# Moving rows of the two convolutions and of the build's one-hots begin at multiples of 16 bytes

### What is the reference?

```python
def _ngcf_conv(x, W1, W2, src, dst, n_nodes):
    ones = jnp.ones(src.shape[0], dtype=x.dtype)
    deg_out = jnp.clip(jax.ops.segment_sum(ones, src, num_segments=n_nodes), 1.0)
    deg_in = jnp.clip(jax.ops.segment_sum(ones, dst, num_segments=n_nodes), 1.0)
    norm = jax.lax.rsqrt(deg_out[src] * deg_in[dst])
    h_src = x[src]
    h_dst = x[dst]
    msg = (h_src @ W1 + h_src * h_dst @ W2) * norm[:, None]
    agg = jax.ops.segment_sum(msg, dst, num_segments=n_nodes)
    return x @ W1 + agg
...
h = jnp.maximum(_layernorm(x, axis=-1), 0.0)
h = _ngcf_conv(h, W1_1, W2_1, src, dst, n)
h = jax.nn.relu(h)
h = _ngcf_conv(h, W1_2, W2_2, src, dst, n)
return x + h
```

### What does the change do?

`parts0` has rows 136 elements (272 bytes) apart in place of 130 (260 bytes), `parts1` 128 elements (256 bytes) in place of 130, and `hots` 56 elements (112 bytes) in place of 49 (98 bytes). What is read and written of each row is the same.

```diff
-PITCH = 130
+PITCH0 = 136
+PITCH1 = 128
+HPITCH = 56
...
-    hots = sb("hots", [128, HOT_RING, USTEPS, Q - 1], FP16)
+    hots = sb("hots", [128, HOT_RING, USTEPS, HPITCH], FP16)
...
-    parts1 = late[:, 0:BLOCKS * PITCH].rearrange("p (q c) -> p q c", c=PITCH)
+    parts1 = late[:, 0:BLOCKS * PITCH1].rearrange("p (q c) -> p q c", c=PITCH1)
...
-    parts0 = los_flat[:, 0:BLOCKS * PITCH].bitcast(FP16).rearrange("p (q c) -> p q c", c=PITCH)
+    parts0 = los_flat[:, 0:BLOCKS * PITCH0].bitcast(FP16).rearrange("p (q c) -> p q c", c=PITCH0)
...
-                    pairs = hots[:, u % HOT_RING, step].bitcast(FP8E5).rearrange("e (v k) -> e k v", k=2)
+                    pairs = hots[:, u % HOT_RING, step, 0:BLOCKS].bitcast(FP8E5).rearrange("e (v k) -> e k v", k=2)
...
-                step = ((u1 - u) * USTEPS + k1 - k) * BLOCKS
-                nc.scalar.activation(bass.AP(to.tensor, to.offset, [to.ap[0], [step, 2], [STEPS * BLOCKS, 8], [1, BLOCKS]]),
+                step = ((u1 - u) * USTEPS + k1 - k) * HPITCH
+                nc.scalar.activation(bass.AP(to.tensor, to.offset, [to.ap[0], [step, 2], [STEPS * HPITCH, 8], [1, BLOCKS]]),
```

### Where does the old version spend its time?

The page is one execution under the profiler, slowest core; times in us unless marked ns, Lnnn a source line. Parts: engine busy times, 40 slices in busy tenths (PEclk is TensorE's granted clock), DMA queues, the critical chain, the costliest instruction groups (busy, mean ns, idle before and its releaser), DMA issues.

```text
span 500.1 us, 19935 instructions
## 1 busy us (share of the span) xinstructions
PE 480.7 (96%) x8037; PEld 453.2 (91%) x8037; DVE 424.5 (85%) x1081; ACT 250.2 (50%) x701; POOL 152.6 (31%) x380
## 2 busy tenths in 40 slices
PE   5789999999999999999999999999999999999996
PEld 5678888888888898999999999999999999999996
DVE  6989899999999959878787877877888888888885
ACT  1399899999999975433333333333111111111111
POOL 3532333234436400444444444442111111111110
PEclk9999999999999999999999999999999999999999
DMA  2329213130202000011111111110000200010010
GB/s 70 95 56 150 71 27 77 28 73 21 71 12 57 3 3 7 3 25 23 24 24 24 24 24 24 23 24 3 3 3 3 45 3 3 3 44 3 3 28 20
DMA packets 38008, 15.31 MB, mean 31 GB/s; under 512 B 34240, under 2 KB 36592, under 8 KB 37917
## 3 DMA queue, kind: packets, MB, share of 16 engines
q1 hardware_dynamic: 36527, 11.88, 12.0%
q0 software_dynamic: 672, 2.01, 1.4%
q10 hardware_dynamic: 718, 0.16, 0.2%
HBM read 6.28 MB, written 4.19 MB: 21 GB/s over the span
## 4 chain that ended last, share of the span: by engine, by line
PE 84%; DMA 5%; DVE 4%; ACT 4%; issue 2%; DVEq 0%; SPq 0%; ACTq 0%
PE diff L1137 30%; PE slab L1044 20%; PE iota_bank L1137 16%; PE diff L1026 9%; DMA work<-mixed 4%; ACT hots L1188 3%; PE diff L1097 2%; PE diff L1093 1%; DMA los<-in_dst_dram 1%; PE diff L995 1%; PE diff L1106 1%; PE turn_t L1073 1%; PE slab L1073 1%; PE diff L1134 1%; PE slab L1137 1%
## 5 line engine op out<-in xcount | busy, mean ns | idle before, releaser
L758 DVE TENSOR_TENSOR los<-mixed,iota_bank 128x5120 bf16<-128x5120 bf16 x49 | 137.9, 2817 | 6.9 <-PE slab L1044 5.4
L1044 PEld LDWEIGHTS slab<-hots,los 128*128 128x128 bf16 x2352 | 119.6, 98 | 13.8 <-issue 0.7
L1044 PE MATMUL slab<-hots,los 128*128 128x98 fp8e5 x2352 | 125.5, 208 | 0.6 <-issue 0.6
L1188 ACT ACTIVATE hots<-diff 128x784 f16<-128x784 f32 x147 | 118.3, 849 | 5.0 <-PE diff L1026 4.7
L1137 PE MATMUL diff<-late,mixed 128*128 128x128 f16 x1567 | 101.3, 219 | 0.0
L1137 PEld LDWEIGHTS diff<-late,mixed 128*128 128x128 fp8e4 x1567 | 95.8, 98 | 0.5
L632 POOL TENSOR_TENSOR work<-work,h 128x64 f32<-128x64 f32 x97 | 31.3, 323 | 212.4 <-DVE work L893 212.4
L1137 PE MATMUL diff<-los,mixed 128*128 128x129 f16 x1470 | 92.4, 220 | 0.0
L1137 PEld LDWEIGHTS diff<-los,mixed 128*128 128x128 fp8e4 x1470 | 87.0, 97 | 0.0
L1026 PE MATMUL diff<-select,mixed 80*128 80x392 f16 x294 | 66.0, 329 | 3.7 <-ACT hots L1188 3.6
L804 DVE TENSOR_SCALAR mixed<-words 128x400 int32<-128x400 int32 x192 | 63.9, 372 | 0.0
(11 more groups left out here) (196 smaller groups left out, 537.0 us busy)
## 6 DMA issues: line engine op xcount, KB each, us to landing
x_sb<-in_x_dram SPq DMA_DIRECT2D x4, 384.0 KB
rows_table<-rows SPq DMA_DIRECT2D x6, 252.0 KB, 2.7
mixed<-rows_table SPq DMA_DIRECT2D x18, 84.0 KB, 2.9
out_dram<-x_sb SPq DMA_DIRECT2D x8, 128.0 KB
los<-in_dst_dram SPq DMA_DIRECT2D x1, 750.0 KB
p_table<-p_rows_sb SPq DMA_DIRECT2D x24, 28.0 KB
work<-mixed SPq DMA_TRANSPOSE x40, 2.3
p_table<-p_rows_sb SPq DMA_DIRECT2D x24, 7.0 KB
```

Source lines behind the costliest of these rows:

```text
L758: nc.vector.tensor_tensor(out=los[:, b % LOS_RING].rearrange("e s (v t) -> e s v t", t=2), in0=key, in1=val, op=ALU.is_equal).then_inc(los ...
L1044: ins = nc.tensor.matmul(to, los[:, u // 2 % LOS_RING, u % 2 * ULOWS + low], pairs, start=(step == 0), stop=(step == USTEPS - 1), skip_gro ...
L1188: nc.scalar.activation(bass.AP(to.tensor, to.offset, [to.ap[0], [step, 2], [STEPS * BLOCKS, 8], [1, BLOCKS]]), diff[m % 2][:, :, 0:HALF].r ...
```

### What were the times without the change?

| | before |
|---|---|
| time, median of 3 runs | 504.19 us (503.28 to 504.68) |
| span of the profiled execution | 500.1 us |
| PE busy | 480.7 us (96%) |
| DVE busy | 424.5 us (85%) |
| ACT busy | 250.2 us (50%) |
| POOL busy | 152.6 us (31%) |
| L1044, 98 columns fp8, x2352 | 125.5 us busy, 208 ns mean |
| L1137, 128 columns fp16 (second convolution), x1567 and x784 | 101.3 and 51.7 us busy, 219 ns mean |
| L1137, 129 columns fp16 (first convolution), x1470 and x735 | 92.4 and 47.7 us busy, 220 ns mean |
| chain that ended last | PE 84%, DMA 5%, DVE 4%, ACT 4%, issue 2% |

### Faster or slower?

New time over old: 0.9857, so faster.

The changed kernel took 495.97 us (492.67 to 498.94, 4 runs) against 503.74 us (500.93 to 504.68, 4 runs) for the one before: ratio 0.9857, interval 0.9811 to 0.9903. Measured again later beside 15 runs of the kernel before, it took 497.03 us (7 runs) against 500.62 us: ratio 0.9914, interval 0.9883 to 0.9945. By these ratios the gain is 7.2 and 4.3 us. The second figure rests on more runs; the two differ mostly because the first four runs of the kernel before were slower (503.74 us) than its later ones (500.62 us).

What follows compares the result with a forecast made beforehand. TensorE was taken to set the time in nearly the whole kernel, at full granted clock. Gains of 2.8 (second convolution), 1.8 (first) and 1.0 us (build) made 504.2 - 5.6, about 498.6 us, range 490.5 to 503.8.

Steps and rivals of the forecast that it cites:

- all three terms: Gains forecast from aligned rows: 2.8 us in the second convolution, 1.8 us in the first, 1.0 us in the build.
- That a matmul pays when its row begins off a multiple of 16 bytes: All three stages: a matmul takes less time when its moving row begins at a multiple of 16 bytes.
- Comparing with the warm-up's 55.8 ns: Warm-up matmuls, 128 columns from one unshifting row, as the rate against which 57.0, 58.3 and 47.0 ns show an excess.
- the prediction's 0.417 ns for a column: Column cost at this clock, giving 56.2 ns for the first convolution and 43.3 ns for the build.
- the whole excess: If all excess over the warm-up's rate were misalignment: 2.8 us second convolution, 5.0 us first, 8.7 us build.
- The second convolution, forecast 2.8 us: Its 256 bytes touch 17 pieces from three of four starts before, 16 after; VectorE has 22 us of slack: 2.8 us.
- The first convolution, forecast 1.8 us: The 129th column touches one more 16-byte piece at either pitch, so a third of 5.0 us is taken: 1.8 us.
- The build, forecast 1.0 us because ScalarE and VectorE stand behind TensorE: Build: seven pieces from any even start; ScalarE (122.22 of 130 us) and VectorE (120.42) would soon hold TensorE: 1.0 us.
- The way to the slower side: Second convolution: excess is fp8 weights, no gain; 256-byte rows collide with writes, 0.8 ns on 2400 matmuls, 506.1 us; slower 0.08.
- That the writes to the moved rows cost the same: Writes to the moved rows keep their sizes and cost the same.

### Why was the prediction right, and which steps were not?

The prediction said 498.6 us, 5.6 us less than before, in a range of 490.5 to 503.8. The measured 495.97 us lies in it, and so does 497.03 us of the second measurement. The sum came out near the truth partly by luck. It held the shorter matmuls to be worth 2.8 us in the second convolution, 1.8 in the first and 1.0 in the build, where they gave back 2.5, 4.0 and 4.1 us, 10.6 in all; waits for DMAs, which the prediction did not name, took part of this back, and by the two ratios 4.3 and 7.2 us were left. The reason under all three terms, the start of a row at a multiple of 16, was wrong.

**The main cause.** TensorE read rows that lay nearly end to end. Where a row began in the 16-byte piece of memory in which the row just read had ended, the matmul that read it took about 2.3 ns longer than one at the new distances. In the kernel before, three of four rows of the first convolution shared such a piece and took 59.1 to 59.4 ns from start to start, and the fourth 55.9 ns; at the new distances every row takes 56.7 ns. The new distances (272, 256, 112 bytes) end every row in a piece of its own, and the mean interval fell from 58.3 to 56.7 ns, from 56.9 to 55.8 ns and in the build from 46.8 to 45.0 ns. TensorE is busy for 96% of the span, so shorter matmuls become time wherever nothing else is waited for.

**That a matmul pays when its row begins off a multiple of 16 bytes: wrong.** Three measurements show it. In the second convolution before the change, row 1 of every four begins 4 bytes off and took 55.2 ns, like row 0. With the new distances and all rows 4 bytes off, the first convolution kept 56.7 ns and the build 45.0 ns, while the second convolution, whose 256-byte rows then share a piece with the row before, went to 58.3 ns. And with the old layout and only the order of the rows changed, so that successive matmuls read rows far apart, the convolutions' intervals fell to 56.8 and 56.0 ns and the kernel took 497.25 against 500.62 us. Alignment helped here because it keeps rows from sharing a piece. The size of 16 bytes is read from which rows pay in the trace of before: of rows 260 bytes apart one in four shares no piece of 16 bytes and is the quickest in the first convolution (55.9 against 59.1 to 59.4 ns), and of rows 98 bytes apart one in eight (44.3 against 46.7 to 47.3 ns). The number of pieces that a row touches shows no cost of its own: in the first convolution a row touches 17 pieces in the old layout and in the new, at 58.3 and 56.7 ns, and in the second, row 1 touches 17 pieces and row 0 touches 16, at 55.2 ns each.

**Comparing with the warm-up's 55.8 ns: right for 128 columns, too low for the others.** The warm-up matmuls, 128 columns of one row read again and again, started 55.8 ns apart, and the second convolution went exactly there with the same fp8 weights, so the weights were not what made it slow. Other matmuls of the kernel before show the prediction's 0.417 ns for a column, to 0.001 ns. Two of their timeline rows:

```profile
20.49 0.83 PE L1026 MATMUL diff<-select,mixed 80*128 80x392 f16 x4
...
257.32 0.28 PE L1093 MATMUL diff<-w_parts,work 128*128 128x64 f16 x4
```

In all such groups of four that began at a granted clock of 1.00, the last two of the three intervals are 165 ns at 392 columns (82 of 84 intervals) and 28.5 ns on average at 64 columns, which makes 136.5 ns over 328 columns, 0.416 ns a column. With 0.417 ns a column from 55.8 ns on, the prediction promised 56.2 ns for the 129 columns of the first convolution and 43.3 ns for the 98 of the build. They stopped at 56.7 and 45.0 ns with every row aligned, 0.9 ns for the 129th column and 10.8 ns less for 30 columns fewer (0.36 ns a column), so that of the 5.0 and 8.7 us that the prediction gave as the whole excess only 4.0 and 4.1 us could be had this way. What holds them there was not tried.

**The second convolution, forecast 2.8 us: near.** Its matmuls gave back 2.5 us. With its rows alone moved the kernel took 499.54 against 501.31 us, ratio 0.9946, and the stage took 153.4 us in each of three profiled executions with the new aligned rows and 155.6 us in each of three with the old rows in their old order. So 2.2 us reach the time.

**The first convolution, forecast 1.8 us: close to what reached the time, by luck.** The argument was that the 129th column touches one more piece at either distance, so that only a third of the excess would go. In fact 1.65 of 2.1 ns went, 4.0 us over 2401 matmuls. Of these, about 2.2 us reached the stage: it took 150.1 us on average in four profiled executions with the new rows, and 152.3 us in three with the old ones in their old order. Waits for the sums that a DMA transposes before TensorE weighs them went from 2.5 to 3.6 us on average, which accounts for 1.1 us of the rest. With these rows alone moved, the kernel took 499.56 against 501.31 us, an interval (0.995 to 1.0009) that leaves no room for the full 4 us.

**The build, forecast 1.0 us because ScalarE and VectorE stand behind TensorE: little gain was right, the engine named was wrong.** Its 2352 matmuls gave back 1.75 ns each, 4.1 us. With the build's rows alone moved the kernel took 502.03 against 501.31 us: nothing reached the time. In the four profiled executions with the new one-hot rows TensorE waited 0.7 to 5.2 us (3.4 on average) for a tile's edge rows brought by DMA, and in the four with the old ones 0 to 1.4 us (0.9). Waits for ScalarE did not grow. In three of the four with the new rows one such wait, of 1.9 to 2.2 us, was also followed by 3.4 us of a granted clock of 0.50, during which 23 or 24 build matmuls stood 83 to 84 ns apart in place of 45, some 0.9 us more for them alone; with the old rows the clock stayed at 1.00 from 15 us to the end of the build. The first execution of the changed kernel had met only 0.7 us of the wait and no such fall. The stage took 163.7 us on average against 164.5, with a spread of 4 us between executions, so its own gain is not told from zero. Why the edge rows land late in one execution and not in another was not tried.

**The way to the slower side**, collisions of rows 256 bytes apart with other engines' writes, did not occur: 55.8 to 55.9 ns for every row. No run shows the 0.8 ns that it put on each matmul. That the writes to the moved rows cost the same held nearly: the medians before and after are 842 and 848 ns for ScalarE's to `hots` (L1188, then L1190), 619 and 618 ns for VectorE's to `parts0` (L864, then L866), and 266 and 267 ns for ScalarE's to `parts1` (L1257, then L1259).

What stays open is the mechanism inside the chip. A cost of 2.3 ns per shared piece accounts for the mean interval of both convolutions in every layout and order that was run, to within 0.2 ns; in the build it was 2.0 ns. It does not account for single intervals: with the rows in mixed order about one interval in four of the first convolution was still at 58 to 60 ns though no piece was shared, made up for by others below the 56.7 ns of the new distances.

### What carries over to other kernels?

When many short matmuls follow one another and their moving rows lie nearly end to end, leave room so that no row begins in the 16-byte piece in which the row before ended, or visit the rows in another order; here that was worth 1 to 1.8 ns of 45 to 58 ns. Look at intervals between starts by row number, and at their mean, not at the mean length of a matmul, which stayed at 218 to 220 ns in both convolutions. Before counting the gain, look for what TensorE will meet next: waits for DMAs, which the prediction had not priced, grew in two of three stages here, by 1.1 us of 4.0 in one and by 2.5 us of 4.1 in the other.

### What did the runs show of the hardware that was not expected?

- Starting 4 bytes off a multiple of 16 costs a moving row nothing by itself: 56.7 ns for 129 columns and 45.0 ns for 98, the same as aligned. Sharing its first piece with the row before costs about 2.3 ns per row in both convolutions and 2.0 ns in the build, counted against the intervals of the new distances (56.7, 55.8 and 45.0 ns).
- Where every row of the second convolution shared a piece, all rows 4 bytes off, the cost per row was about the same, 2.4 ns: 58.3 against 55.8 ns.
- The order in which 49 rows are read was worth 0.6% of the kernel (0.4 to 0.8) with the layout unchanged.
- After waits of 1.9 to 2.2 us in a stage where TensorE is otherwise busy, the granted clock fell in three executions to 0.50 for 3.4 us, and matmuls of 98 columns followed one another at 83 to 84 ns in place of 45.0. In one of these executions it stayed at 1.00 after another wait, of 1.8 us.
